# Non-local attention: weighted-sum steps in four groups instead of six, and other places for the small matmuls

## The edit

The 11 steps stood in six groups (2, 2, 2, 2, 2, 1) behind tiles 11, 17, 23, 29, 35 and 39; they now stand in four groups (3, 3, 2, 3) behind tiles 13, 21, 29 and 37. In a tile's turn the small matmuls are issued ahead of the group. The output projection moves from tile 11 to 13, the transposes from 14 to 21, g's projection from 20 to 5, the row of maxima from 27 to 29: each directly ahead of a group. The projection of theta and phi moves from 24 to 17, and the copies and additions that belong to all these on ScalarE and VectorE move with them.

```diff
-        STEPS_AFTER = {11: (0, 1), 17: (2, 3), 23: (4, 5), 29: (6, 7), MT + 3: (8, 9), MT + 7: (10,)}
+        STEPS_AFTER = {13: (0, 1, 2), 21: (3, 4, 5), 29: (6, 7), MT + 5: (8, 9, 10)}
         AFTER_LAST_SUM = 4
-        AFTER_COPY = 9
-        AFTER_OUT, AFTER_NORM, AFTER_BACK, AFTER_ADD = 11, 12, 14, 15
-        AFTER_G, AFTER_G_BIAS = 20, 21
-        AFTER_PROJ, AFTER_HI = 24, (25, 26, 27, 28)
+        AFTER_COPY = 5
+        AFTER_OUT, AFTER_NORM, AFTER_BACK, AFTER_ADD = 13, 13, 21, 21
+        AFTER_G, AFTER_G_BIAS = 5, 5
+        AFTER_PROJ, AFTER_HI = 17, (17, 18, 19, 20)
         SLOTS = 4 * CHUNKS
         LEAD = 8
-        AFTER_NMAX, AFTER_ROW, AFTER_ROW_COPY = SLOTS - 1 - LEAD, 27, 27
+        AFTER_NMAX, AFTER_ROW, AFTER_ROW_COPY = SLOTS - 1 - LEAD, 29, 29
```

## What the kernel has to compute

```python
g_x = _proj(x, Wg, bg).transpose(0, 2, 1)        # 4096 x 32
theta_x = _proj(x, Wt, bt).transpose(0, 2, 1)
phi_x = _proj(x, Wp, bp)
f = jnp.einsum('bnd,bdm->bnm', theta_x, phi_x)   # 4096 x 4096
f_div_C = jax.nn.softmax(f, axis=-1)
y = jnp.einsum('bnm,bmd->bnd', f_div_C, g_x)
W_y = jnp.einsum('od,bdhw->bohw', Ww, y) + bw[None, :, None, None]
return W_y + x
```

## Where the time went without the edit

| | |
|---|---|
| time, median of 3 runs | 705.32 us (705.14 to 705.91) |
| profiled execution, its own time | 706.16 us |
| its span, slowest core (all cores: 700.7 to 704.2 us) | 704.2 us |
| TensorE matmuls busy | 636.4 us, 90% |
| VectorE / ScalarE / GpSimd busy | 502.4 / 359.7 / 480.3 us |
| TensorE busy from 290 to 650 us, per 40 us | 38.3 to 39.3 us, granted clock 1.00 |
| reductions of the maxima (L992), mean | 684 ns, 512 of them |
| exponentials (L944), mean | 605 ns, 512 of them |
| first layer, about | the first 240 us |

### Its profile

One profiled execution on the slowest core, in us unless ns is written; L12 is line 12 of the kernel. 1 busy time (PEld: TensorE's weight loads), 2 busy tenths in 40 slices (PEclk: granted clock), 3 DMA queues, 4 the chain that ended last, 5 costly groups with the idle time before them and its releaser, 6 DMA issues.

```text
span 704.2 us, 11218 instructions; the slowest of 8 cores (700.7 to 704.2 us)
## 1 busy us (share of the span) xinstructions
PE 636.4 (90%) x4224; PEld 345.2 (49%) x4224; DVE 502.4 (71%) x789; ACT 359.7 (51%) x656; POOL 480.3 (68%) x249
## 2 busy tenths in 40 slices
PE   3899697867699999999999999999999999999996
PEld 1235353536476554555455554555555555555432
DVE  3378878886888676676667676777777777777553
ACT  2141313027235756575665757565565665656663
POOL 4006555557845897979779797988778887788810
PEclk9999989898567999999999999999999999999999
DMA  8021100000000000000000000000000000000000
GB/s 200 3 70 37 35 2 1 2 1 1 0 1 1 0 9 1 9 0 8 1 8 1 8 9 1 8 1 9 0 8 8 1 8 0 9 8 1 7 8 8
DMA packets 4788, 8.80 MB, mean 12 GB/s; under 512 B 1024, under 2 KB 1408, under 8 KB 4736
## 3 DMA queue, kind: packets, MB, share of 16 engines
q1 hardware_dynamic: 3584, 6.97, 4.2%
q10 hardware_dynamic: 1152, 1.13, 0.7%
HBM read 5.99 MB, written 2.10 MB: 11 GB/s over the span
## 4 chain that ended last, share of the span: by engine, by line
PE 59%; ACT 10%; DVE 7%; issue 4%; POOL 3%; ACTq 0%; POOLq 0%; DVEq 0%
PE ps L819 21%; PE ps L873 17%; PE ps L784 13%; ACT prob L944 5%; POOL acc L486 3%; DVE tmax L992 3%; PE ps L831 2%; PE ps L63 2%; PE ps L840 1%; PE ps L72 1%; ACT ph L927 1%; DVE yn L1032 1%; ACT staged L104 1%; DVE av L378 1%; PE ps L793 1%
## 5 line engine op out<-in xcount | busy, mean ns | idle before, releaser
L992 DVE TENSOR_REDUCE tmax<-ps 128x1 f32<-128x512 f32 x512 | 323.7, 684 | 125.8 <-PE ps L784 122.5
L944 ACT ACTIVATE prob<-ps 128x512 f32<-128x512 f32 x512 | 270.4, 605 | 180.6 <-PE ps L873 178.2
L740 POOL TENSOR_TENSOR sums<-prob 128x1024 f32<-128x1024 f32 x75 | 179.6, 2395 | 62.9 <-ACT prob L944 62.4
L873 PE MATMUL ps<-th,ph 100*128 100x512 f32 x512 | 219.6, 434 | 2.8 <-ACT prob L944 2.8
L784 PE MATMUL ps<-ph,th 96*128 96x512 f32 x512 | 212.7, 420 | 8.6 <-DVE av L378 3.9
L743 POOL TENSOR_TENSOR sums<-sums,prob 128x1024 f32<-128x1024 f32 x75 | 178.0, 2373 | 23.6 <-ACT prob L944 15.6
L819 PE MATMUL ps<-prob,gt 128*32 128x512 f32 x1024 | 170.2, 598 | 2.1 <-DVE sum_last L1006 1.2
L873 PEld LDWEIGHTS ps<-th,ph 100*128 100x128 f32 x512 | 96.9, 191 | 109.2 <-issue 61.9
L822 PE MATMUL ps<-sums,ones 128*32 128x512 f32 x256 | 121.9, 598 | 0.0
L784 PEld LDWEIGHTS ps<-ph,th 96*128 96x128 f32 x512 | 101.5, 199 | 28.9 <-issue 7.9
L486 POOL TENSOR_TENSOR acc<-acc,av 128x512 f32<-128x512 f32 x56 | 71.2, 1271 | 12.7 <-DVE av L378 5.4
(11 more groups left out here) (75 smaller groups left out, 463.4 us busy)
## 6 DMA issues: line engine op xcount, KB each, us to landing
xw<-in_x SPq DMA_DIRECT2D x16, 297.0 KB, 4.9
out_dram<-osb SPq DMA_DIRECT2D x16, 128.0 KB, 2.2
headsum_sel<-in_headsum_sel ACTq DMA_DIRECT2D x1, 544.0 KB, 10.1
weights<-in_weights ACTq DMA_DIRECT2D x1, 256.0 KB, 3.5
w_proj<-in_w_proj ACTq DMA_DIRECT2D x1, 128.0 KB, 9.4
ident<-in_ident ACTq DMA_DIRECT2D x1, 64.0 KB, 10.7
bias_g<-in_bias_g ACTq DMA_DIRECT2D x1, 64.0 KB, 10.8
w_out<-in_w_out ACTq DMA_DIRECT2D x1, 32.5 KB, 10.3
```

The lines of the kernel that those rows point to most:

```text
L740: nc.gpsimd.tensor_tensor(sums[:, d], a, b, ALU.add).then_inc(four_added, 1)
L873: nc.tensor.matmul(ps[:, n % SCORE_BANKS, :], ph[j][0:KR + ROWS, t * P:(t + 1) * P], th[j][0:KR + ROWS, cols], start=True, stop=True).then ...
L944: nc.scalar.activation(prob[:, prob_slot(g, t), :], ps[:, (MT * g + t) % SCORE_BANKS, :], ACT.Exp).then_inc(exp_done, 1)
L992: nc.vector.tensor_reduce(tmax[:, m % 2, k % 4, k // 4:k // 4 + 1], ps[:, ring_bank("slot", n), :], AX_X, ALU.max).then_inc(max_free, 1)
```

## Forecast, written ahead of the run

The prediction took TensorE to bound the second layer. Savings of 0.62 + 0.49 + 0.5 = 1.6 us a block, 24 us over 15 blocks, less 5 us given back, took 705.3 to 686 us, between 677 and 700.

## Timing with the edit

Change in run time: +1.8%.

| | before | after |
|---|---|---|
| time, median | 705.25 us (4 runs, 705.14 to 705.91) | 717.75 us (4 runs, 715.63 to 720.97) |
| ratio, 95% interval | | 1.0179 (1.0134 to 1.0224): slower by 1.3 to 2.2% |
| profiled execution, its own time | 706.16 us | 719.4 us |
| its span, slowest core | 704.2 us | 717.5 us (all cores: 711.0 to 717.5 us) |
| TensorE busy | 636.4 us, 90% | 636.9 us, 89% |

What follows compares the result with a forecast made beforehand.

Steps and rivals of the forecast that it cites:

- TensorE sets the pace: Second layer: TensorE is busy nearly all the time, so a microsecond leaving its stream is gained if nobody else becomes late.
- Two groups less: TensorE's stream: entering and leaving a group costs 0.31 us; four groups in place of six save 0.62 us a block.
- No more wait of the transposes: Transposes on TensorE: their wait for the normalised rows, 0.49 us each, goes.
- shared switches: TensorE: transposes, row of maxima and, in half the blocks, g's projection stop breaking runs of pairs; about 0.5 us a block.
- 5 us given back: Runs of up to eight pairs, and the last block where ScalarE limits: small waits there, 5 us taken off for both.
- the last step's sum would be ready: End of a run: GpSimd and VectorE must have the last step's sum ready two pairs earlier; no wait in the 686 us.
- strongest way to the other side: TensorE waits for a bank or the last sum, 0.5 us in each of four runs: 711 us; chance of slower 0.08.

## Afterwards

### Why the prediction was wrong

**Main cause of the measured outcome.** The four-group schedule lets VectorE's last sum of each block be issued 0.07 us behind a GpSimd addition, and the two cannot run at the same time: 2.82 us instead of 0.68 us for the sum, and TensorE waits 1.2 us for it in blocks 1 to 7 and 2.2 us in the next seven, 23.6 us in all (the two blocks after these, where the sum takes 0.69 us, bring it to 25.7 us). With only one wait added, that holds GpSimd's next addition back until the sum is made, the changed kernel took 689.1 us instead of 717.75 us. With the sum made on GpSimd itself it took 693.9 us. With only the last group merged in the kernel before, it took 753.15 us instead of 705.3 us.

**Why they meet.** GpSimd's end of the six-tile sum releases both VectorE's last sum and, if the exponentials are there, GpSimd's own next addition. Before, a group of two steps stood behind tile 35, so the exponentials of tiles 36 and 37 came late and GpSimd waited 0.83 us for them; VectorE's sum began in that gap, 0.45 us ahead of GpSimd's addition, and kept its 0.68 us. After, the eight pairs of tiles 30 to 37 run in a row ahead of the group, the exponentials that GpSimd needs are ready when its sum ends, and it goes on at once. Both are released by one event, and GpSimd's begins 0.07 us ahead.

**What kind of addition collides.** Until the last block, the last sum is the only operation of VectorE here that reads two operands from SBUF. VectorE's reductions, which read PSUM, keep their pace beside GpSimd's additions, in the trace of the kernel after: six in 3.67 us from 400.13 us on, while GpSimd adds from 398.87 to 403.77 us. The Trainium skill says this in "SBUF — State Buffer", section "Who interferes with whom": a VectorE instruction with two SBUF inputs contends with a GpSimd instruction that reads SBUF, and the second to issue blocks until the first has finished. The trace agrees: the sum, 0.68 us by itself, ended 0.55 us after GpSimd's addition had. In the other order it agrees as well: with the last sum made on GpSimd, one of these sums began 0.05 us behind a VectorE addition of two SBUF operands of 1.23 us and took 2.30 us instead of 1.27 us. That the shared port is the mechanism is the Trainium skill's statement, in the same section; the runs show the collision, its order and its price, not the port.

**The clock.** A second, smaller price. Between 250 and 640 us the clock stays at 2.4 GHz in the kernel before and in the three kernels without these stops; the changed kernel has two falls to 1.2 GHz there on most cores (three on the slowest), each of about 3.4 us and costing about 1.5 us: some 3 to 5 of the 28.6 us between 717.75 and 689.1 us. It has one more in the last block, but so has the kernel with GpSimd held back, on six of its eight cores, on most of them about 5 us after a stop of 0.95 us. In blocks 1 to 7, with stops of 1.2 us, no fall followed; with stops of 2.2 us some did; with stops of 2.96 us, in the kernel with the last group alone merged, each time, and there with one of seven stops of 1.93 us. So the length of the stop does not decide alone. The connection rests on these six kernels; no run changed the stops without changing the collision.

**The steps of the prediction.**

- TensorE sets the pace, and what leaves its stream is gained as long as nobody else becomes late: the first half held once the collision was gone (689.1 us). The condition did not hold for the change as it was.
- Two groups less, 0.62 us a block: not shown to be too large. With GpSimd held back and the small operations at their old places the kernel took 702.0 us. That is 0.6 us a block less than before in the blocks without small projections and 0.2 us in those with them, but TensorE waits 0.2 us and 0.84 us there for a last sum that comes late. Without these waits it would be about 0.8 and 1.0 us (an estimate from the same numbers; a copy that stands earlier is in it too).
- No more wait of the transposes, 0.49 us a block: held. They start 0.29 us behind the matmul ahead of them instead of 0.88 us.
- That and shared switches, 1.0 us a block or 15 us: the new places of the small operations are worth 702.0 - 689.1 = 12.9 us, 1.7 us a block in the first half and 0.35 us in the second. That this comes near 15 us is in part luck: some 7 us of it is the wait for the late last sum, which the new places end and which the prediction did not have among its gains.
- 5 us given back by runs of eight pairs and in the last block: not seen. With GpSimd held back, TensorE's weight loads waited 12.9 us for ring banks from 300 to 650 us, against 9.4 us before, but by the starts of the matmuls some 5 us were lost in each kernel. Reductions in a queue took 0.61 us each, not 0.64 us. The last block took 21.5 us where the clock did not fall in it, against 22.0 us before, and 23.1 us where it did.
- The failing step: that the last step's sum would be ready. The prediction named this in its strongest way to the other side, gave a slower kernel 8 in 100, and priced the wait at 0.5 us, as a question of how many pairs earlier the sum was wanted. It took the length of the sum as unchanged. The order in which the sum and GpSimd's next addition would be issued was not worked out, and it makes the 0.68 us of the sum into 2.82 us: TensorE waits 1.2 to 2.2 us a block, 23.6 us in all. The clock, at 2.4 GHz throughout this stretch before, was not in the sum either.

With the collision away the time is 689.1 us, against 686 us forecast. That it comes so near is in part luck: the late sum that the new places end was not among the gains, and the 5 us given back were not seen.

### What to carry to other kernels

When a schedule moves, list the instructions that one semaphore releases on two engines at once, and look at what each reads: a VectorE addition with both operands in SBUF and a GpSimd addition ran one behind the other here, and whichever came second paid nearly all that was left of the first (2.1 us of 2.35 us, 1.0 us of 1.23 us). If the second is on the way to the bottleneck, hold the other one back with a wait; here this cost GpSimd 0.8 us a block and gave 28.6 us. And look at the granted clock behind every stop of TensorE: here some stops of 2.2 us and all of 2.96 us cost more than their length.

### What the runs showed of the hardware that was not expected

- A 128x512 f32 addition of two SBUF operands on VectorE: 0.68 us beside an idle GpSimd, 2.69 to 2.84 us when it began 0.07 to 0.2 us behind a 128x1024 GpSimd addition of 2.35 us.
- The same addition on GpSimd: 1.27 us, and 2.30 us when it began 0.05 us behind a 128x1024 VectorE addition of two SBUF operands of 1.23 us.
- The granted clock need not fall during a stop: after one of 2.2 us TensorE was busy again for 1.7 us at 2.4 GHz before it fell, and around one of 2.96 us it fell 0.6 us before the end.
- One table entry that takes a group out of TensorE's stream made the kernel 47.8 us slower; its 16 waits for the last sum come to 35.6 us, against 1.2 us before, and most of the rest is the lower clock.
